# Attention with three turned banks in place of two, and one bank in place of two for norms, q, router and output

### What is the reference?

```python
# x: (2, 1024, 256), ctx: (2, 154, 256), 16 heads of 16
x = x + tanh(g_xattn) * xattn(layernorm(x), ctx, ctx, mask, ...)
x = x + tanh(g_ffn) * moe(layernorm(x), ...)     # shared MLP + top 2 of 8 experts

def xattn(q, k, v, mask, Wq, bq, Wk, bk, Wv, bv):
    qp, kp, vp = (heads(a @ W.T + b) for ...)
    scores = where(mask == 1, -inf, qp @ kp.T / sqrt(256))
    return softmax(scores) @ vp
```

### What does the change do?

A third turned bank takes the place of one misc bank. The remaining misc bank serves all five uses in turn, each one waiting until the one before it has been read; their places among the units are moved, on all three engines. The third turned bank also stands in for the misc bank in the preparation and as the fourth hidden bank of the experts' part.

```diff
-S_BANKS, T_BANKS = 3, 2
+S_BANKS, T_BANKS = 3, 3
-        pv_bank, misc = ps("products_pv"), [ps("misc_0"), ps("misc_1")]
+        pv_bank, misc = ps("products_pv"), ps("misc")
-        x_bank, y_bank, h_bank = t_bank[0], (pv_bank, t_bank[1]), (*s_bank, misc[1])
+        x_bank, y_bank, h_bank = t_bank[0], (pv_bank, t_bank[1]), (*s_bank, t_bank[2])
-        def misc_of(use):
-            return misc[use % 2 if use < M_ALONE else 0]
-        def misc_frees(use):
-            return max(use, 1) if use < M_ALONE else use + 1
...
 TensorE: y_turned, out_turned
-                pe.wait_ge(m_free, misc_frees(use))
+                pe.wait_ge(m_free, use + 1)
 TensorE: turn
-                pe.wait_ge(t_free[(i + 1) % NT], step + (2 if i == 2 else 1))
+                pe.wait_ge(t_free[i], step + 1)
 TensorE: body
-                    if u == 0 and more:
+                    if u == 1 and more:
                         y_turned(use_of(g, "y1"), y1)
-                    if u in (4, 5) and more:
-                        q_product(use_of(g, "q"), (u - 4,))
-                    if u == 6 and g >= 2:
+                    if u in (5, 6) and more:
+                        q_product(use_of(g, "q"), (u - 5,))
+                    if u == 9 and g >= 2:
                         y_turned(use_of(g, "y2"), y2)
-                    if u == 12 and g >= 2:
+                    if u == 13 and g >= 2:
                         router_logits(use_of(g, "router"))
-                    if u == 13 and g:
+                    if u == 15 and g:
                         out_turned(g, use_of(g, "out"))
 ScalarE: body
-                    if u == 1 and more:
+                    if u == 2 and more:
                         hi_of(y1t_hi[:, :, :], use_of(g, "y1"))
-                    if u == 6 and more:
+                    if u == 7 and more:
                         q_hi_of(use_of(g, "q"))
-                    if u == 7 and g >= 2:
+                    if u == 10 and g >= 2:
                         hi_of(y2t_hi[:, :, :], use_of(g, "y2"))
 VectorE: body
-                    if u == 2 and more:
+                    if u == 3 and more:
                         lo_of(y1t_lo[:, :, :], y1t_hi[:, :, :], his_of(g, "y1"), use_of(g, "y1"))
-                    if u == 7 and more:
+                    if u == 8 and more:
                         q_lo_of(g + 1)
-                    if u == 8 and g >= 2:
+                    if u == 11 and g >= 2:
                         lo_of(y2t_lo[:, :, :], y2t_hi[:, :, :], his_of(g, "y2"), use_of(g, "y2"))
-                    if u == 13 and g >= 2:
+                    if u == 14 and g >= 2:
                         logits_of(g - 2, use_of(g, "router"))
-                    if u == 14 and g:
+                    if u == 15 and g:
                         group_out(g - 1, use_of(g, "out"))
```

More of the change, by code:

```diff
@@ L369, in build @@
         k_bank = ((t_bank[1], pv_bank), (s_bank[1], s_bank[2]))
-        x_bank, y_bank, h_bank = t_bank[0], (pv_bank, t_bank[1]), (*s_bank, misc[1])
+        x_bank, y_bank, h_bank = t_bank[0], (pv_bank, t_bank[1]), (*s_bank, t_bank[2])
         M_ALL = 5 * GROUPS
-        M_ALONE = M_ALL - 5
-        def misc_of(use):
-            return misc[use % 2 if use < M_ALONE else 0]
-        def misc_frees(use):
-            return max(use, 1) if use < M_ALONE else use + 1
         def use_of(g, what):
@@ L781, in _ @@
             for k in range(KC):
-                bank = (misc[1], t_bank[0])[k]
+                bank = (t_bank[2], t_bank[0])[k]
                 for b in range(B):
@@ L787, in y_turned @@
             def y_turned(use, y):
-                pe.wait_ge(m_free, misc_frees(use))
+                pe.wait_ge(m_free, use + 1)
                 for k in range(KC):
                     for j in range(GT):
-                        last = nc.tensor.transpose(misc_of(use)[:, (k * GT + j) * P:(k * GT + j + 1) * P], y[:, j, k * P:(k + 1) * P], ident[:, :])
+                        last = nc.tensor.transpose(misc[:, (k * GT + j) * P:(k * GT + j + 1) * P], y[:, j, k * P:(k + 1) * P], ident[:, :])
                 last.then_inc(m_full, 1)
@@ L800, in q_product @@
                         for i, (w, y) in enumerate(((wq_hi, y1t_hi), (wq_lo, y1t_hi), (wq_hi, y1t_lo))):
-                            last = mm(misc_of(use)[:, hf * GN:(hf + 1) * GN], w[:, k, hf * P:(hf + 1) * P], y[:, k, :],
+                            last = mm(misc[:, hf * GN:(hf + 1) * GN], w[:, k, hf * P:(hf + 1) * P], y[:, k, :],
                                       start=k == 0 and i == 0, stop=k == KC - 1 and i == 2)
@@ L893, in out_turned @@
                 pe.wait_ge(ot_done, g + 1)
-                pe.wait_ge(m_free, misc_frees(use))
+                pe.wait_ge(m_free, use + 1)
                 for hf in range(HALVES):
                     for j in range(GT):
-                        last = nc.tensor.transpose(misc_of(use)[:, j * D + hf * P:j * D + (hf + 1) * P], ot[:, hf, j * P:(j + 1) * P], ident[:, :])
+                        last = nc.tensor.transpose(misc[:, j * D + hf * P:j * D + (hf + 1) * P], ot[:, hf, j * P:(j + 1) * P], ident[:, :])
                 last.then_inc(m_full, 1)
@@ L906, in router_logits @@
                         for i, y in enumerate((y2t_hi, y2t_lo)):
-                            last = mm(misc_of(use)[:, j * 2 * NE:(j + 1) * 2 * NE], y[:, k, j * P:(j + 1) * P],
+                            last = mm(misc[:, j * 2 * NE:(j + 1) * 2 * NE], y[:, k, j * P:(j + 1) * P],
                                       wr_parts[:, k].rearrange("p a e -> p (a e)"), start=k == 0 and i == 0, stop=k == KC - 1 and i == 1)
@@ L1028, in counts @@
                 pe.wait_ge(counts_in, 1)
-                mm(misc[0][:, 0:P], before_p[:, :], both[:, :, :].rearrange("p t e -> p (t e)"), start=True, stop=True)
-                mm(misc[0][:, P:2 * P], ones[:, :], both[:, :, :].rearrange("p t e -> p (t e)"), start=True, stop=True)\
+                mm(misc[:, 0:P], before_p[:, :], both[:, :, :].rearrange("p t e -> p (t e)"), start=True, stop=True)
+                mm(misc[:, P:2 * P], ones[:, :], both[:, :, :].rearrange("p t e -> p (t e)"), start=True, stop=True)\
                     .then_inc(counts_full, 1)
@@ L1043, in slot_table @@
                     for t in range(TILES):
-                        last = mm(misc[0][:, 0:QS], row_hot[:, k, t, :], col_hot[:, k, t, :],
+                        last = mm(misc[:, 0:QS], row_hot[:, k, t, :], col_hot[:, k, t, :],
                                   start=k == 0 and t == 0, stop=k == TOPK - 1 and t == TILES - 1)
@@ L1070, in hi_of @@
                 act.wait_ge(m_full, use + 1)
-                A(out, misc_of(use)[:, :], ACT.Copy).then_inc(m_hi, 1)
+                A(out, misc[:, :], ACT.Copy).then_inc(m_hi, 1)
             def q_hi_of(use):
@@ L1075, in q_hi_of @@
                 for hf in range(HALVES):
-                    last = A(q_hi[:, hf, :], misc_of(use)[:, hf * GN:(hf + 1) * GN], ACT.Identity, bias=bq_neg[:, hf:hf + 1])
+                    last = A(q_hi[:, hf, :], misc[:, hf * GN:(hf + 1) * GN], ACT.Identity, bias=bq_neg[:, hf:hf + 1])
                 last.then_inc(q_his, 1)
@@ L1150, in _ @@
                 A(w[:, :, :], s_bank[i][:, :], ACT.Copy).then_inc(wkv_ready, 1)
-            for k, bank in enumerate((misc[1], t_bank[0])):
+            for k, bank in enumerate((t_bank[2], t_bank[0])):
                 act.wait_ge(prep_full, 4 + k)
@@ L1258, in lo_of @@
                 dve.wait_ge(m_hi, n)
-                V.tensor_tensor(out, misc_of(use)[:, :], hi.bitcast(FP32), ALU.subtract).then_inc(m_free, 1)
+                V.tensor_tensor(out, misc[:, :], hi.bitcast(FP32), ALU.subtract).then_inc(m_free, 1)
             def q_lo_of(g):
@@ L1263, in q_lo_of @@
                 for hf in range(HALVES):
-                    last = V.scalar_tensor_tensor(q_lo[:, hf, :], misc_of(q_use(g))[:, hf * GN:(hf + 1) * GN], bq_neg[:, hf:hf + 1],
+                    last = V.scalar_tensor_tensor(q_lo[:, hf, :], misc[:, hf * GN:(hf + 1) * GN], bq_neg[:, hf:hf + 1],
                                                   q_hi[:, hf, :].bitcast(FP32), ALU.add, ALU.subtract)
@@ L1302, in group_out @@
                 V.tensor_tensor(att[:, :, :].rearrange("p t (h d) -> p t h d", d=HD),
-                                misc_of(use)[:, :].rearrange("p (t h d) -> p t h d", t=GT, d=HD),
+                                misc[:, :].rearrange("p (t h d) -> p t h d", t=GT, d=HD),
                                 rden_all.unsqueeze(3).to_broadcast([P, GT, H, HD]), ALU.mult).then_inc(m_free, 1)
@@ L1372, in logits_of @@
                 dve.wait_ge(m_full, use + 1)
-                sums = misc_of(use)[:, 0:GT * 2 * NE].rearrange("p (t a e) -> p t e a", t=GT, a=2)
+                sums = misc[:, 0:GT * 2 * NE].rearrange("p (t a e) -> p t e a", t=GT, a=2)
                 V.tensor_reduce(logits[:, bass.ds(g * GT, GT), :], sums, axis=AX.X, op=ALU.add).then_inc(m_free, 1)
@@ L1544, in places @@
```

(6 more changed lines are left out.)

### Where does the old version spend its time?

The page is one execution under the profiler, slowest core; times in us unless marked ns, Lnnn a source line. Parts: engine busy times, 40 slices in busy tenths (PEclk is TensorE's granted clock), DMA queues, the critical chain, the costliest instruction groups (busy, mean ns, idle before and its releaser), DMA issues.

```text
span 560.0 us, 13262 instructions
## 1 busy us (share of the span) xinstructions
PE 511.9 (91%) x4255; PEld 466.8 (83%) x4255; DVE 465.5 (83%) x1112; ACT 372.5 (67%) x1143; POOL 146.9 (26%) x181
## 2 busy tenths in 40 slices
PE   4779899899889899799999999999999999999993
PEld 3566566666666689799999999999999999999993
DVE  4665787787787799997898998998998999988588
ACT  2498898898898842225586787686785676756330
POOL 3200100000000012003255355354464454523100
PEclk9899999999999999799999999999999999999997
DMA  7855634336121110351586786876776767651653
GB/s 211 230 148 132 213 81 124 91 82 221 48 67 48 39 40 20 136 184 29 175 289 230 234 248 226 250 244 207 250 258 215 247 216 250 197 194 39 216 163 103
DMA packets 71246, 92.32 MB, mean 165 GB/s; under 512 B 11685, under 2 KB 58149, under 8 KB 71077
## 3 DMA queue, kind: packets, MB, share of 16 engines
q1 hardware_dynamic: 66405, 79.08, 44.6%
q0 software_dynamic: 4512, 12.33, 7.3%
q10 hardware_dynamic: 288, 0.39, 0.3%
HBM read 72.27 MB, written 12.24 MB: 151 GB/s over the span
## 4 chain that ended last, share of the span: by engine, by line
PE 58%; issue 25%; DVE 10%; ACT 2%; DMA 1%; SPq 1%; POOL 1%; DVEq 0%; POOLq 0%; ACTq 0%
PE scores L982 22%; PE products_pv L997 12%; PE turned L997 11%; PE misc L982 7%; DVE X L1704 2%; PE turned L968 1%; DVE pj_lo L1446 1%; PE turned L869 1%; DMA X<-in_x_dram 1%; SPq L408 1%; DVE fc_lo L1321 1%; PE misc L801 1%; PE products_pv L886 1%; ACT prob L1095 1%; ACT h_f L1179 1%
## 5 line engine op out<-in xcount | busy, mean ns | idle before, releaser
L1179 ACT ACTIVATE h_f<-scores,b_now 128x256 f32<-128x256 f32 (+1 forms) x186 | 73.6, 447 | 63.5 <-PE scores L982 44.2
L1095 ACT ACTIVATE prob<-scores,negmax 128x154 f32<-128x154 f32 x256 | 97.5, 400 | 24.2 <-DVE negmax L1273 24.2
L982 PE MATMUL scores<-rows_turned_hi,fc_hi 128*128 128x256 f32 (+1 forms) x372 | 104.3, 280 | 1.2 <-DVE fc_lo L1321 1.1
L982 PE MATMUL scores<-rows_turned_lo,fc_hi 128*128 128x256 f32 (+1 forms) x372 | 103.9, 279 | 0.0
L982 PE MATMUL scores<-rows_turned_hi,fc_lo 128*128 128x256 f32 (+1 forms) x372 | 103.9, 279 | 0.0
L1125 ACT ACTIVATE pj_hi<-raw_pj 128x512 fp32r<-128x512 f32 x100 | 60.3, 628 | 47.6 <-PE turned L997 46.8
L1273 DVE TENSOR_REDUCE negmax<-scores 128x2 f32<-128x308 f32 x128 | 59.3, 472 | 31.6 <-PE scores L855 30.3
L1468 DVE TENSOR_TENSOR ht_lo<-h_f,ht_hi 128x512 fp32r<-128x512 f32 (+1 forms) x124 | 78.0, 629 | 3.4
L997 PE MATMUL products_pv<-pj_hi,ht_hi 128*128 128x256 f32 x248 | 72.5, 292 | 4.2 <-DVE ht_lo L1468 4.0
L982 PEld LDWEIGHTS scores<-rows_turned_hi,fc_hi 128*128 128x128 f32 x372 | 70.6, 190 | 2.6 <-issue 2.6
L982 PEld LDWEIGHTS scores<-rows_turned_hi,fc_lo 128*128 128x128 f32 x372 | 70.6, 190 | 0.0
(11 more groups left out here) (214 smaller groups left out, 1379.9 us busy)
## 6 DMA issues: line engine op xcount, KB each, us to landing
raw_pj<-in_L_ffn_Wproj_dram SPq DMA_DIRECT2D x46, 512.0 KB, 5.1
raw_fc<-in_L_ffn_Wfc_dram SPq DMA_DIRECT2D x23, 1024.0 KB, 4.9
q_rows<-q_hi SPq DMA_DIRECT2D x56, 64.0 KB, 2.0
v_blocks<-fc_lo POOLq DMA_DIRECT2D x4, 640.0 KB, 6.1
vs<-v_blocks SPq DMA_DIRECT2D x4, 640.0 KB, 4.7
z_of_choice<-z_rows SPq DMA_DIRECT2D x4, 640.0 KB, 6.8
X<-in_x_dram SPq DMA_DIRECT2D x8, 256.0 KB, 5.2
x_rows<-y SPq DMA_DIRECT2D x8, 256.0 KB, 2.1
```

Of the source, the lines that this page charges most:

```text
L982: last = mm(h_bank[p][:, c * BN:c * BN + tiles * P], w[:, k, hid], xx[:, k, 0:tiles * P], start=k == 0 and i == 0, stop=k == KC - 1 and i ...
L1095: last = A(prob[:, n, h * KV:(h + 1) * KV], s_bank[(g * UNITS + u) % S_BANKS][:, (h - h0) * KV:(h - h0 + 1) * KV], ACT.Exp, bias=negmax[:, ...
L1179: last = A(h_f[:, p, c, 0:tiles * P], h_bank[p][:, c * BN:c * BN + tiles * P], ACT.Gelu_apprx_tanh, bias=b1_now[:, par, 2 * p + c:2 * p + ...
```

### How fast was the old version?

| what | before |
|---|---|
| median of 3 runs | 563.79 us (562.08 to 564.03) |
| the profiled execution | 561.78 us, span 560.0 us |
| mean granted TensorE clock | 0.981 |
| TensorE busy | 511.9 us (91%) |
| VectorE busy | 465.5 us (83%) |
| ScalarE busy | 372.5 us (67%) |
| stretch 105 to 125 us (attention), of 20 us | TensorE 17.81, VectorE 15.57, ScalarE 17.06 |

### What was predicted before the run?

The prediction took the in-order hand-over of score banks from VectorE's minimum to ScalarE's exponentials as the bound. Adding 1.7 and removing 0.95 us in five groups, less about 1 us elsewhere, took 563.8 to 566.8; it predicted 566.5 us, range 559 to 571.

### What happened to the run time?

The edit cost 2.4% of the run time.

| what | before | after |
|---|---|---|
| median | 563.62 us (562.08 to 564.03) | 576.65 us (574.24 to 580.48), 4 runs |
| ratio | | 1.0243, 95% interval 1.0183 to 1.0302 |
| the profiled execution | 561.78 us, span 560.0 us | 577.01 us, span 575.3 us |
| mean granted TensorE clock | 0.981 | 0.959 |
| TensorE, VectorE, ScalarE busy | 511.9, 465.5, 372.5 us | 522.2, 465.8, 374.2 us |

The change made the kernel slower by 13 us. VectorE and ScalarE do what they did; TensorE is busy 10.3 us longer with as many instructions, at a lower mean clock.

The account below looks back on a forecast made before the run.

Parts of the forecast that it names:

- A group costs 1.7 us more through the output between two minima: Attention, VectorE: output moved behind unit 15's minimum puts 1.43 us plus about 0.3 us of waiting before the next group's exponentials.
- Removed bank waits give 0.95 us a group: Attention: the 0.76 us bank wait ahead of the value products goes, plus 0.2 us counted from the others.
- The sum of 0.8 us in each of five full groups: Attention: 1.7 us added less 0.95 us removed, about 0.8 us a group, plus 4 us over five full groups.
- The first group and the end give back about 1 us: Outside the five full groups: about 1 us returned, taken off the plus 4 us.
- value products hide this wait: Shared bank: second norm chained behind q's low part, router behind second norm; TensorE's value products hide most of it.
- The other side, 557 us, by TensorE running ahead: Attention: unit 15's minimum over 1 us earlier, output in slack, some 1 us a group gained; faster given 0.23.

### Why was the prediction wrong?

The forecast was 566.5 us, range 559 to 571; the kernel took 576.65 us. The main cause of the outcome is the new places in the order of the work, not the banks. With the moved places alone in the old banks the kernel took 583.77 us, 3.65% more than before. The third turned bank gives back some 1.6% (with it left idle the changed kernel took 584.90 us, with it 576.65 us), and slower by 2.4% remains. Putting the output back alone lowered the ratio from 1.0243 to 1.0076, some 9.4 us. With six useless transposes of TensorE in its wait ahead of the router's products as well, the kernel took 562.96 us against 562.22 before.

- *A group costs 1.7 us more through the output between two minima.* Right in mechanism, too large in size. From the minimum of unit 15 to the next exponentials it went from 2.11 to 3.67 us, 1.56 more, and to 2.10 with the output put back. But that minimum also came sooner: at a granted clock of 1.00 (with the wait ahead of the router filled) 18.3 us behind the first exponentials of its group, against 19.0 before. Of the 1.56 us, 0.92 remained in a group at full clock, 21.98 us against 21.06 with the output put back.
- *Removed bank waits give 0.95 us a group.* Right in number in the new order: 1.0 us, by groups at a granted clock of 1.00, 22.97 us with two turned banks against 21.98 with three. The prediction read it from waits in the old order, and there no run shows it: with the output put back, the third bank and the other moved places together brought a group from 21.12 to 21.06 us, 0.06 less.
- *The sum of 0.8 us in each of five full groups.* Near for a group at full clock, 21.98 against 21.12 us, 0.86, but partly by luck: the output was worth 0.92 us in place of 1.7, and all the rest gave back 0.06 in place of 0.95. Each of groups 2 to 5 lost 2.41.
- **The step that failed:** every term was taken at the durations of the old rows, as though TensorE's clock stayed at 1.00. It fell to half once in each of these groups, behind a wait of 0.66 us and eight router products of 16 columns. The value products went from 1.07 to 1.93 us, and they stand ahead of the last scores. This term was missing. It measures 1.55 us a group (23.53 us with the fall, 21.98 with the wait filled), and 1.42 us between two groups of one kernel, with the output put back, that differ in the clock alone. The page "TensorE: Matmul & The Clock Gate" of the Trainium skill, section "A second HAM failure mode: psum-queue depth-cycling", tells of short idle times between groups of products that make the clock swing between its two levels; this trace agrees, with 1.00 and 0.50.
- *The first group and the end give back about 1 us.* Wrong in sign: 0.3 us were lost ahead of group 2, 3.0 us in group 6, 1.7 in group 7 and 0.6 at the end, and the clock fell to 0.50 in each of the last three. In group 7 the loss goes with the fall: with the output put back it took 20.13 us with a fall, and with the wait ahead of the router filled as well 18.72 us without one, against 18.86 before. In group 6, TensorE waited 2.4 us at the turn of the second norm for q's low part in the shared bank, and the clock fell right behind. I had said that value products hide this wait. In groups 2 to 5 only 0.4 us of it showed; in group 6, where ScalarE splits the experts' first weights beside it, they did not. How much of the 3.0 us this wait makes stays open: with the moved places alone and two misc banks group 6 had no such wait and took 25.91 us, against 25.11 with the change. The changed kernel with the output put back and the wait ahead of the router filled still took 23.50 us for group 6 against 22.08, and the clock fell there too.
- *The other side, 557 us, by TensorE running ahead.* TensorE did run ahead up to the score banks: it waited 11.4 us there for exponentials. At full clock this brought the minimum of unit 15 0.7 us sooner, which is not enough to hide the output.

In all four groups from 2 to 5 the clock makes 6.2 us of 9.6, and the other 3.4 us are what the moved places cost at full clock with the third bank's gain taken off. The two are not independent. With the output put back alone the clock fell in one of these four groups in place of all four, which is why that removed more than 0.9 us a group. Why the late output makes a fall behind the router more frequent is not shown. It also leaves TensorE waiting 0.67 and 0.61 us at the start of a group, and with the router's stretch filled up the clock fell, in some groups, behind those and a third wait of 0.66.

What stays open is what exactly brings the clock down. The kernel before had single waits of 0.76 us with no fall, and groups of one kernel with the same instructions and nearly the same waits differed in it.

### What carries over to other kernels?

When a change moves small work to other places in a full pipeline, price the new place first: here the moved places cost 3.65% and the freed bank returned some 1.6%. Serial VectorE work between the last reduction of one group and the first of the next was 0.92 us of a group of 21. Before adding up the terms, look for new places where TensorE waits or does thin products ahead of work on the path; the time of everything behind may change with the clock, as the value products here, 1.93 us in place of 1.07. Read the granted clock by group, and compare groups at the same clock to separate a waiting cost from a clock cost.

### What did the runs show of the hardware?

Adding six useless transposes of TensorE in a wait of 0.66 us made the changed kernel faster, from a ratio of 1.0243 (1.0183 to 1.0302) to 1.0138 (1.0108 to 1.0167), and in three of the four groups from 2 to 5 the granted clock then stayed at 1.00, where it had fallen to 0.50 in all four. In the changed kernel with the output put back, groups with the same instructions took 21.06 us at a clock of 1.00 and 22.48 us where it fell.
